# A graph kernel's setup: loading and comparing the 80 keys in front of each edge

### Which function is being tuned?

```python
deg_out = segment_sum(w, s); deg_in = segment_sum(w, d)      # self loops added
wn = w * inv_sqrt_out[s] * inv_sqrt_in[d]
def step(h, _):
    agg = segment_sum(h[s] * wn[:, None], d)
    return 0.9 * agg + 0.1 * feat_0
h = scan(step, feat, K=10)
x = layernorm(x + h)
# then: score = exp(clip(sum(K[src] * Q[dst] * E / sqrt(8)), -5, 5)); msg = V[src] * score
# x = layernorm(x + segment_sum(msg, dst))
```

### Which lines change?

A load of the fold tiles now brings, for partition p of each tile, only the 80 keys in front of edge p of that tile (`REACH`), in up to 8 rounds or 32 tiles per load (`FOLD_LOAD`). All tiles of a load are compared by one instruction and reduced with max by a second. The four tiles of a round are neighbours now, and the mask `prior` isn't used for it. A new check, `count_reach`, counts in 128 overlapping stretches of `dst` whether a target has more than 80 edges; its 888 values per partition are loaded by one more DMA. VectorE releases the rounds of a load together, as before.

```diff
+FOLD_LOAD = 8
+REACH = 80
+REACH_FROM = 36864
+REACH_ROW = 808
...
-    bad = sb("bad", [P, 8])
+    bad = sb("bad", [P, 9])
...
+    LOADS += [(c, i, min(ROUNDS_OF_LOAD[c], CHUNKS[c][0] - i)) for c in CHUNK_ORDER[1:] for i in range(0, CHUNKS[c][0], ROUNDS_OF_LOAD[c])]
...
     def round_tiles(r):
         c, i = ROUND_OF[r]
+        if c >= SUM_CHUNKS:
+            return [CHUNK_AT[c] + i * STREAMS + s for s in range(STREAMS)]
...
+        sp.dma_start(reach_i, bass.AP(dst.tensor, dst.offset + REACH_FROM - REACH, [[REACH_ROW, P], [1, REACH_ROW + REACH]])).then_inc(reach_loaded, 16)
...
+            if c >= SUM_CHUNKS:
+                at = (CHUNK_AT[c] + i * STREAMS) * P - REACH
+                act.dma_start(fold_in[n % 2][:, 0:m * STREAMS, :], bass.AP(key_rows.tensor, key_rows.offset + at, [[1, P], [P, m * STREAMS], [1, REACH]])).then_inc(rows_loaded[n % 2], 16)
+                return
             at = (CHUNK_AT[c] + i - near) * P
-            for a, of in enumerate((key_rows,) if c >= SUM_CHUNKS else (key_rows, edge_weight)):
+            for a, of in enumerate((key_rows, edge_weight)):
...
-        v.tensor_copy(prior_ps, prior[:, :])
...
+        def count_reach():
+            dve.wait_ge(reach_loaded, 16)
+            link(v.tensor_copy(reach_f, reach_i))
+            link(v.tensor_tensor(reach_at[:, 0:REACH_ROW], reach_f[:, REACH:REACH + REACH_ROW], reach_f[:, 0:REACH_ROW], ALU.is_equal))
+            link(v.tensor_reduce(bad[:, 7:8], reach_at[:, 0:REACH_ROW], AX, ALU.add))
...
-                e = slice(at * P, (at + 2) * P)
-                for s, t in enumerate(round_tiles(rnd)):
-                    last = v.scalar_tensor_tensor(junk[:, s, 0:2 * P], keys[:, s, e], key[:, t:t + 1], prior_ps, ALU.is_equal, ALU.mult, accum_out=same_before[:, t - SUM_TILES:t - SUM_TILES + 1])
-                last.then_inc(rows_done, 1)
-                dve.wait_ge(rows_done, rnd + 1)
...
+                if at == 0:
+                    m = LOADS[load][2]
+                    n, t = m * STREAMS, round_tiles(rnd)[0]
+                    of_load, from_sum = slice(t, t + n), slice(t - SUM_TILES, t - SUM_TILES + n)
+                    v.tensor_tensor(fold_same[:, 0:n, :], fold_in[load % 2][:, 0:n, :], key[:, of_load].unsqueeze(2).broadcast_to([P, n, REACH]), ALU.is_equal).then_inc(rows_done, m)
+                    dve.wait_ge(rows_done, rnd + m)
+                    fold(v.tensor_reduce(same_before[:, from_sum], fold_same[:, 0:n, :], AX, ALU.max))
...
+                    dve.sem_inc(adds_ready, 1)
...
+            if rnd == 10:
+                count_reach()
```

More of the change, by code:

```diff
@@ L1226, in fast @@
     junk = carve(STREAMS, 5 * P)
+    fold_same = junk.rearrange("p s e -> p (s e)")[:, 0:STREAMS * FOLD_LOAD * REACH].rearrange("p (t e) -> p t e", e=REACH)
     hot_lo = carve(2, HB, P)
+    reach_at = hot_lo.rearrange("p a t c -> p (a t c)")
+    reach_i = reach_at[:, 0:REACH_ROW + REACH].bitcast(I32)
+    reach_f = reach_at[:, REACH_ROW + REACH:2 * (REACH_ROW + REACH)]
+    assert REACH_FROM <= SUM_TILES * P - REACH and REACH_FROM + P * REACH_ROW >= DENSE_TILES * P and 2 * (REACH_ROW + REACH) <= 2 * HB * P
     hot_hi = carve(2, HB, NB + SPAN)
@@ L1234, in fast @@
     nth_tile = carve(FOLD_TILES)
-    fold_keep = carve(STREAMS, LOAD_ROUNDS[1], dt=I32)
-    fold_else = carve(STREAMS, LOAD_ROUNDS[1], dt=I32)
+    fold_keep = carve(STREAMS * FOLD_LOAD, dt=I32)
+    fold_else = carve(STREAMS * FOLD_LOAD, dt=I32)
     spill_top = carve(8)
@@ L1258, in fast @@
     row_at = [(u_sb, 0), (arena, 0)], [(x_sb, 0), (arena, STREAMS * ROW)]
+    assert STREAMS * FOLD_LOAD * REACH <= STREAMS * ROW
+    fold_in = [kinds[0][0][:, kinds[0][1]:kinds[0][1] + STREAMS * FOLD_LOAD * REACH].rearrange("p (t e) -> p t e", e=REACH) for kinds in row_at]
     row_in = [[z[:, at:at + STREAMS * ROW].rearrange("p (s e) -> p s e", s=STREAMS) for z, at in kinds] for kinds in row_at]
@@ L1346, in fast @@
     assert LN_BLOCKS % 2 == 0 and 2 * D == P and KVQ_STORES[-1][1] == LN_PAIRS
-    pads_set, consts, nat_loaded, w_loaded = sem("pads_set"), sem("consts"), sem("nat_loaded"), sem("w_loaded")
+    zeros_set, consts, nat_loaded, w_loaded = sem("zeros_set"), sem("consts"), sem("nat_loaded"), sem("w_loaded")
     nat_floats, nat_turned, nat_copied = sem("nat_floats"), sem("nat_turned"), sem("nat_copied")
-    bad_counted, bad_summed, pre, blank_set = sem("bad_counted"), sem("bad_summed"), sem("pre"), sem("blank_set")
+    bad_counted, bad_summed, pre = sem("bad_counted"), sem("bad_summed"), sem("pre")
     CLEARED = [((COLS, GROUP),)] + [((0, GROUP // 2), (GROUP // 2, GROUP))] * (GROUPS - 2) + [TOP_PIECES]
@@ L1368, in fast @@
     checks_made = sem("checks_made")
+    reach_loaded = sem("reach_loaded")
     key_stored = sem("key_stored")
@@ L1578, in fast @@
     LOADS = [(CHUNK_ORDER[0], sum(FIRST_LOADS[:z]), m) for z, m in enumerate(FIRST_LOADS)]
-    LOADS += [(c, i, min(LOAD_ROUNDS[CHUNKS[c][1]], CHUNKS[c][0] - i)) for c in CHUNK_ORDER[1:] for i in range(0, CHUNKS[c][0], LOAD_ROUNDS[CHUNKS[c][1]])]
+    ROUNDS_OF_LOAD = [LOAD_ROUNDS[near] if c < SUM_CHUNKS else FOLD_LOAD for c, (n, near) in enumerate(CHUNKS)]
+    LOADS += [(c, i, min(ROUNDS_OF_LOAD[c], CHUNKS[c][0] - i)) for c in CHUNK_ORDER[1:] for i in range(0, CHUNKS[c][0], ROUNDS_OF_LOAD[c])]
     assert sum(FIRST_LOADS) == CHUNKS[CHUNK_ORDER[0]][0]
@@ L1622, in setup_sp @@
     def setup_sp(sp):
-        sp.wait_ge(pads_set, 1)
+        sp.wait_ge(zeros_set, 1)
         for a, nat in ((dst, dst_nat), (src, src_nat), (edge_weight, w_nat)):
@@ L1628, in setup_sp @@
             sp.dma_start(nat[QF - FULL:QF - FULL + 1, QB - 1, 0:REST], a[QF * GE:E].rearrange("(p i) -> p i", p=1)).then_inc(done, 16)
-        sp.wait_ge(blank_set, 1)
+        sp.wait_ge(zeros_set, 2)
         sp.dma_start(dense_v[0:1, :], blank[0:1, :]).then_inc(dense_cleared[GROUPS - 1][-1], 16)
         clear(sp, GROUPS - 1, *TOP_PIECES[-1]).then_inc(dense_cleared[GROUPS - 1][-1], 16)
+        sp.dma_start(reach_i, bass.AP(dst.tensor, dst.offset + REACH_FROM - REACH, [[REACH_ROW, P], [1, REACH_ROW + REACH]])).then_inc(reach_loaded, 16)
         sp.wait_ge(rows_loaded[0], 16)
@@ L1971, in setup_dve @@
             v.memset(nat[:, QB - 1, :], 0)
-        v.memset(w_nat[:, QB - 1, :], 0.0).then_inc(pads_set, 1)
-        v.memset(blank[:, :], 0.0).then_inc(blank_set, 1)
+        v.memset(w_nat[:, QB - 1, :], 0.0).then_inc(zeros_set, 1)
+        v.memset(blank[:, :], 0.0).then_inc(zeros_set, 1)
         dve.wait_ge(nat_loaded, 16 * 6)
@@ L1999, in setup_dve @@
         iota_ps = banks[:, 7, 0:P]
-        prior_ps = banks[:, 7, P:3 * P]
         v.tensor_copy(iota_ps, iota_f[:, :])
-        v.tensor_copy(prior_ps, prior[:, :])
         v.tensor_copy(dst_i, dst_f)
@@ L2038, in count_outside @@
         def count_outside():
-            v.memset(bad[:, :], 0.0)
+            v.memset(bad[:, 0:7], 0.0)
             link(v.tensor_tensor(rel[:, :], dst_f, base, ALU.subtract))
@@ L2092, in count_negative @@
             link(v.tensor_reduce(bad[:, 5:6], src_f, AX, ALU.add))
-            link(v.tensor_reduce(bad[:, 7:8], bad[:, 0:7], AX, ALU.add))
+            link(v.tensor_reduce(bad[:, 8:9], bad[:, 0:8], AX, ALU.add))
             dve.sem_inc(bad_counted, 1)
@@ new lines, in setup_dve @@
+                if at == 0:
[5 more added lines that the diff above has]
+                    fold(v.tensor_reduce(same_before[:, from_sum], fold_same[:, 0:n, :], AX, ALU.max))
+                    v.tensor_scalar(fold_keep[:, 0:n], same_before[:, from_sum], 0.0, -1.0, ALU.is_gt, ALU.add)
+                    fold(v.scalar_tensor_tensor(fold_else[:, 0:n], same_before[:, from_sum], 0.0, trash[:, from_sum], ALU.is_gt, ALU.mult))
+                    fold(v.tensor_tensor(add_idx[:, of_load], dense_idx[:, of_load], fold_keep[:, 0:n], ALU.bitwise_and))
+                    fold(v.tensor_tensor(add_idx[:, of_load], add_idx[:, of_load], fold_else[:, 0:n], ALU.bitwise_or))
+                    dve.sem_inc(adds_ready, 1)
@@ L2220, in setup_dve @@
                 dve.wait_ge(rows_done, rnd + 1)
-            if rnd + 1 == ROUNDS or ADDS_READY[rnd + 1] > ADDS_READY[rnd]:
                 dve.sem_inc(adds_ready, 1)
@@ L2576, in setup_pe @@
                 pe.wait_ge(bad_counted, 1)
-                mm(banks[0:1, 6, 0:1], bad[:, 7:8], ones[:, 0:1], start=True, stop=True, skip_group_check=True).then_inc(bad_summed, 1)
+                mm(banks[0:1, 6, 0:1], bad[:, 8:9], ones[:, 0:1], start=True, stop=True, skip_group_check=True).then_inc(bad_summed, 1)
             if n == hots_upto(FOLD_ROUNDS - 1):
```

### What did one profiled run look like?

One profiled execution on the slowest core, in us unless ns is written; L12 is line 12 of the kernel. 1 busy time (PEld: TensorE's weight loads), 2 busy tenths in 40 slices (PEclk: granted clock), 3 DMA queues, 4 the chain that ended last, 5 costly groups with the idle time before them and its releaser, 6 DMA issues.

```text
span 9451.7 us, 147025 instructions
## 1 busy us (share of the span) xinstructions
PE 7974.5 (84%) x50439; PEld 4253.4 (45%) x50439; DVE 4550.7 (48%) x13997; ACT 5553.7 (59%) x7291; POOL 6980.4 (74%) x7533
## 2 busy tenths in 40 slices
PE   3877728999999999999999999999999766666666
PEld 3776613333333333333333333333333456666665
DVE  8999823333333333333333333333333555566666
ACT  2444306888888888888788888888888311111111
POOL 6777766777777777777777777777777577777776
PEclk5555559999999999999999999999999677677776
DMA  9993428999999999999999999999999555555554
GB/s 360 362 346 127 158 34 289 358 341 349 347 339 345 333 352 347 338 344 336 342 346 333 349 335 350 345 338 345 335 346 341 146 146 144 146 145 144 146 143 122
DMA packets 1397635, 2644.38 MB, mean 280 GB/s; under 512 B 684234, under 2 KB 723181, under 8 KB 1396624
## 3 DMA queue, kind: packets, MB, share of 16 engines
q1 hardware_dynamic: 989328, 2214.41, 65.7%
q0 software_dynamic: 233888, 257.77, 10.5%
q10 hardware_dynamic: 173664, 162.70, 5.4%
HBM read 2401.68 MB, written 232.39 MB: 279 GB/s over the span
## 4 chain that ended last, share of the span: by engine, by line
POOL 49%; PE 21%; issue 17%; DVE 9%; DMA 4%; ACT 1%; SPq 0%; DVEq 0%; POOLq 0%; ACTq 0%
POOL arena L1791 32%; PE banks L2636 16%; POOL arena L1807 16%; DVE arena L2128 4%; DVE arena L2199 2%; POOL dense L1760 2%; PE banks L2594 2%; DMA arena<-node_rows,src_idx 2%; PE banks L2698 1%; ACT arena L1842 1%; DVE arena L2218 1%; DMA dense<-arena 1%; PE banks L2691 1%; DMA x_sb<-key_rows 0%; PE banks L2736 0%
## 5 line engine op out<-in xcount | busy, mean ns | idle before, releaser
L1862 ACT ACTIVATE arena<-arena 128x1024 f32<-128x1024 f32 x4900 | 4760.9, 1044 | 1302.1 <-DMA arena<-dense 1252.8
L1791 POOL DMA_INDIRECT arena<-node_rows,src_idx x4528 | 4273.4, 944 | 1401.5 <-issue 1369.6
L2636 PE MATMUL banks<-arena,u_sb 128*64 128x512 f32 x11760 | 2606.7, 594 | 199.5 <-ACT arena L1862 199.4
L2636 PE MATMUL banks<-arena 128*64 128x512 f32 x12000 | 2658.9, 593 | 0.0
L1807 POOL DMA_INDIRECT arena<-kv_rows,src_idx x1563 | 1482.4, 948 | 544.8 <-issue 476.0
L2636 PEld LDWEIGHTS banks<-arena,u_sb 128*64 128x64 f32 x11760 | 859.6, 137 | 1626.1 <-issue 1537.9
L2636 PEld LDWEIGHTS banks<-arena 128*64 128x64 f32 x12000 | 884.0, 137 | 1446.8 <-issue 1369.8
L1760 POOL DMA_INDIRECT dense<-arena x1028 | 1009.5, 982 | 397.5 <-issue 322.4
L2340 DVE TENSOR_SCALAR arena<-banks,step_rel,w_tab 128x64 f32<-128x64 f32 x4538 | 1214.4, 337 | 116.5 <-DVE arena L2351 87.8
L2412 DVE MEMSET arena<- 128x128 f32 x510 | 83.9, 165 | 2003.9 <-PE banks L2691 1999.9
L1944 ACT ACTIVATE banks<-arena 128x64 f32<-128x64 f32 x196 | 44.6, 228 | 1670.8 <-DVEq L2496 1663.8
(11 more groups left out here) (301 smaller groups left out, 5321.4 us busy)
## 6 DMA issues: line engine op xcount, KB each, us to landing
arena<-dense SPq DMA_DIRECT2D x3490, 512.0 KB
dense<-blank SPq DMA_DIRECT2D x8, 13056.0 KB, 109.6
arena<-in_dst_dram SPq DMA_DIRECT2D x195, 512.0 KB
arena<-node_rows,src_idx POOLq DMA_INDIRECT x4528
dense<-blank SPq DMA_DIRECT2D x1, 50000.0 KB, 218.2
arena<-in_edge_attr_dram SPq DMA_DIRECT2D x195, 256.0 KB
x_sb<-key_rows ACTq DMA_DIRECT2D x27, 1792.0 KB
u_sb<-key_rows ACTq DMA_DIRECT2D x22, 1792.0 KB
```

Source lines behind the costliest of these rows:

```text
L1791: gp.indirect_dma_start(out=rows_in[:, n % ROWS, s, :], out_offset=None, in_=rows, in_offset=bass.IndirectOffsetOnAxis(ap=idx.bitcast(U32) ...
L1862: nc.scalar.activation(planes[:, q % PLANES, half, :], ring[:, n % SLOTS, :], ACT.Relu, scale=-1.0 if half else 1.0).then_inc(planes_act, 1)
L2636: done = mm(banks[h * D:(h + 1) * D, sum_slot(k, g), :], u, rows[:, h * 512:(h + 1) * 512], start=first, stop=last, tile_position=(0, h * ...
```

### How long did it take before?

| what | value |
|---|---|
| median of 3 runs | 9455.04 us (9452.98 to 9458.24) |
| profiled execution | 9451.7 us |
| busy, share of the span | TensorE 84%, GpSimd 74%, ScalarE 59%, VectorE 48% |
| busy between 400 and 600 us | VectorE 183.83, TensorE 154.59, GpSimd 149.32 us (156 instructions) |
| busy between 600 and 800 us | VectorE 189.15, TensorE 156.31, GpSimd 147.98 us |
| busy between 1300 and 1400 us | GpSimd 75.91 us, VectorE 1.31, TensorE 0 |
| DMA between 200 and 600 us | 372 GB/s |
| DMA between 600 and 800 us | 207 GB/s |

### What happened to the run time?

Change in run time: +0.39%.

The changed kernel takes 9488.48 us (9488.28 to 9496.10, 5 runs) against 9455.04 us (9451.12 to 9458.24, 5 runs): ratio 1.0039, 95% interval 1.0026 to 1.0051. It is some 33 us slower. The profiled span went from 9451.7 to 9486.5 us, and the first expansion of a row of the matrix by ScalarE, the first work of the steps, from 1453.09 to 1494.69 us, so the setup became 41.6 us longer.

The account below looks back on a forecast made before the run. GpSimd's scatters were taken to bound the setup. Credits of 5 us for waits on VectorE, 5 to 10 for friction and 0 to 5 for landings and clears summed to about 14 us: 9441 us, 8 in 10 between 9400 and 9490.

Parts of the forecast that it names:

- a slower end in the DMA queue: Key loads in setup: small pieces queue singly behind clear pieces; under the last clear some 60 us lost, giving 9515 us.
- VectorE's savings are nearly worthless there: Setup: 150 to 250 us of compare work leave VectorE, but nearly none of it lies on the path.
- friction between VectorE and the scatters: GpSimd's scatters in setup: their mean's excess over the median, 25 us, may be friction with VectorE; 5 to 10 us credited.
- GpSimd's wait for VectorE: Setup: 24.2 us in all, 18.7 of it before the first scatter and hardly shortened; 5 us credited.
- The waits for clears: GpSimd in setup: 14.3 us, may shrink a little as less is read beside them; 0 to 5 us together with landings.
- the landings: GpSimd's waits on landings in setup: 36.7 us, may shrink a little; 0 to 5 us together with clears.
- served in groups: Key load pieces beside clears in the DMA engines: if served in groups, nothing is lost; held likelier than one by one.

### Why the prediction of a small gain was wrong

The forecast was 14 us faster, within a range that held the measured time; the kernel became 33 us slower. The main cause is that the new compare, one VectorE instruction of up to 2.8 us with both inputs in SBUF, holds the GpSimd scatter (the indirect DMA that writes a tile's weights into the matrix) that starts during it until it ends. 26 scatters were 46.6 us longer for it. GpSimd is the setup's bound, so this lies on the path. With the compared keys copied to PSUM and read there, and nothing else changed, the ratio to the old kernel fell from 1.0039 to 0.9996; with 24 such compares, and nothing else, added to the old kernel, it rose to 1.0054. The prediction looked for a slower end in the DMA queue alone and named no way in which one long VectorE instruction could cost GpSimd time. That its range held the result is luck, as the path there was another.

- That GpSimd bounds the setup and VectorE's savings are nearly worthless there: right. The compare work fell from some 400 to 143.5 us, and with the hold removed the time came out the same as before, not 260 us less. VectorE waited instead, 202 us more for TensorE and 62 us more for loads.
- That friction between VectorE and the scatters would shrink with VectorE's work, worth 5 to 10 us: this is the step that failed, in its sign. The scatters' time rose by 48.4 us. Reading their excess over the median (24.6 us before) as friction was right at least in part, but what counts is the kind and the length of single instructions, not VectorE's work in all. The trace of the old kernel had the evidence: beside its one product of 6.7 us with inputs in SBUF one scatter took 4.05 us. The old kernel's compares, and its one-hot compares, read one input from PSUM; the change put a long one with both in SBUF there. Cut into one per round, up to eight short ones in a row, the same work held scatters for about 10 us only.
- The Trainium skill, "SBUF — State Buffer", "Who interferes with whom", states that a VectorE instruction with two SBUF inputs contends with a GpSimd instruction that reads SBUF; the runs agree if the scatter counts as one, with 1.9 us held per added compare. The same section infers that `tensor_tensor` does not stall the making of descriptors; here it did delay these indirect DMAs. It also says `tensor_reduce` never contends on this chip; the trace agrees, the 2.8 us reduce held none.
- A part of the old kernel's friction is of another kind. Between 90 and 106 us scatters were lengthened beside casts and scalar operations whose only tensor input lies in SBUF: the scatter in the lines below took 1.72 us in place of 0.96. No run changed these instructions, so what decides there stays open:

```profile
91.71 0.98 DVE L2098 CAST arena<-arena 128x1568 f32<-128x1568 int32 x1
92.10 1.72 POOL L1760 DMA_INDIRECT dense<-arena  x1 [0.30 <-issue]
92.73 0.98 DVE L2099 TENSOR_SCALAR arena<-src_idx 128x1568 int32<-128x1568 int32 x1
```

- That GpSimd's wait for VectorE would shrink by 5 us: wrong, it rose by 5.8 us. One wait of 8.4 us for the load of the second group of tiles is new. The waits for clears, credited together with the landings with 0 to 5 us, vanished wholly (14.3 us), as GpSimd came there later; the landings cost 2.0 us more.
- That DMA pieces would likelier be served in groups than one by one behind pieces of a clear: wrong. Key pieces and clear pieces went one for one (4546 and 4545 packets in 50 us). What was foreseen as the strongest way to a slower end was real as a mechanism, but its price was one and a half to two times too high: the prediction had 0.16 us for each key piece beside the 2 KB clears and twice that under the last clear, so 41 and some 80 us for a load of 32 tiles; the loads took 27 and 41 us. GpSimd had work for about as long and VectorE was ahead, so it cost the total nothing that shows: with the new loads kept and every tile compared by itself the ratio was 1.0001. With twice the pieces it did cost, about 146 us. The Trainium skill, "DMA: Bandwidth & Descriptors", "Queues, rings and completion order", has the engines change queues only after a packet of typically 9 to 17 descriptors. The trace doesn't agree for these transfers, if a piece is a descriptor: key pieces recur every 0.18 us, one clear piece and one key piece apart.

What stays open: why the part behind the setup, of the same code, took between 7985 and 8009 us in the profiled runs (7991.8 in the changed kernel, 7998.6 before), which is why the time rose by 33 to 35 us and the setup by 41.6; and whether the waits for landings, which rose from 38.7 to 53.2 us once the hold was gone (36.7 us in the old kernel), come from the key and weight loads beside them. Between 1100 and 1200 us the DMA share was 0.53 with the keys in PSUM against 0.12 in the old kernel, but no run took these loads away.

### What carries over to other kernels?

Before merging many short VectorE instructions into few long ones, ask what GpSimd does meanwhile: if it issues indirect DMAs on the path, keep one input of each long two-input VectorE instruction in PSUM, or keep the instructions short. Look at the mean of the bounding instructions against their median, and at the longest, with what ran beside it. And beside a bulk transfer that shares the engines count the pieces of a load and not only its bytes: the same bytes in twice the pieces cost 146 us here.

### What did the hardware show unexpectedly?

- A scatter starting during a compare of 2560 elements with both inputs in SBUF took 3.13 us instead of 0.96; with one input in PSUM, beside a compare as long, 0.95 us. Held scatters ended 0.82 to 0.85 us after the compare, in the changed kernel as in the old one with added compares, and one that started 0.01 us before a compare was not held.
- A queue of short pieces and one of long pieces went piece for piece: 320 B beside 4000 B (4546 and 4545 in 50 us), and 160 B beside 2 KB (10145 and 10057 in 60 us). The long pieces set the pace of the short ones.
- With 260 us of work taken from VectorE its rounds ended 59 us later. The freed time is not shown to be the cause: with every tile compared by itself again, on the new loads, they ended 96 us later (features issued at 1328.3 us), and in the old kernel with 24 more compares 58 us later (1290.5 us). Why stays open.
